# A two-layer graph kernel: attention rounds in another order, odd adjacency rows spread over two rounds, TensorE's steps written out

## The chip, the cores and the metric

One core of a Trainium2 chip runs the whole kernel. The metric is the device time of one execution in microseconds. Times of single instructions come from one profiled execution, counted from the start of its span.

## What is computed

There are 3327 nodes with 512 features each, and a 0/1 adjacency `adj` of 3327 x 3327 (int32). Layer 0 is an attention layer with 4 heads of 128 features, and layer 1 averages over neighbours:

```python
h = max(layernorm(x), 0)
hh = (h @ W).reshape(N, 4, 128)
s = attn_self[i] + attn_neigh[j]            # per head
score = leaky(s * adj, 0.2), where adj > 0, else -9e15
x = x + softmax_j(score) @ hh               # layer 0
h = max(layernorm(x), 0)
keep = the first 64 neighbours of each row
nb = (keep @ h) / max(count, 1)
out = x + leaky(h @ W_line.T + b_line) + where(count > 0, leaky(nb @ W_nb.T + b_nb), 0)
```

## The kernel before, in words

Nodes are split by parity into even and odd ones; each parity has Q = 13 tiles of 128 nodes, so NT = 26 tiles in all. Five engines run programs of their own, written out by hand and tied by semaphores. Every order below is therefore the order of the source.

**Stage A** normalises the rows of x, forms the product with W, and brings in the even rows of the adjacency. Adjacency rows travel in units: 128 rows times one of two column halves (7 and 6 column tiles). For each unit SP issues a DMA into `adj_i`, ScalarE casts int32 to uint8 (`cast`, L640) into `adj8_a` or `adj8_b`, TensorE transposes the 7 or 6 tiles (`half`, L1141) into a PSUM bank, and VectorE copies them to the resident transposed adjacency `adjT` (`copy_half`, L819). There are 26 even units and 26 odd ones.

**The attention rounds** follow. A round (h, c) handles head h and the 13 destination tiles of parity c. It has 26 steps, one for each source tile. For a step VectorE makes the weights P = max(R, word) * adjT (`p_step`, L909, one instruction of 128 x 1664), and TensorE multiplies them with the source tile's features: 13 destination tiles times 3 matmuls of 129 columns (L1238, L1240, L1241), 39 matmuls a step. P has two buffers. `p_step` for a step waits until TensorE has finished the step two before.

The features of a source tile are held as a high and a low part in 16 bits. ScalarE makes the high part (`kh_high`, L689), VectorE the low one (`kh_low`, L902), once per head and tile. At the end of a round VectorE forms the denominators (`denominators`, L943 to L953), and ScalarE scales and copies the 13 results out of PSUM (`normalise`, L707): first the two banks that all rounds share (`s_evs`), then the three that the round has to itself (`s_ev`). The next round may run the first 27 matmuls of its step 0 before the shared banks are free.

The order of the rounds is (0,0), (0,1), (1,0), (1,1), (2,0), (2,1), (3,0), (3,1). They are called rounds 0 to 7 below, in either kernel by the place in its own order. Round 0 needs even rows of the adjacency alone, and all 26 odd units come in during it, one per step (`adj_half` before each step, `copy_half` after it). Round 1 needs odd rows. Between rounds 0 and 1 VectorE works through `counts` (L917 to L930, small instructions on the neighbour counts) and 13 `kh_low` of head 1. Rounds 1 to 5 each carry 13 `kh_low`. Their first one stands behind `p_step` of step 1 and waits for a `kh_high`, which on ScalarE stands behind the 13 `normalise`. In rounds 6 and 7 TensorE waits before its first matmul for every `normalise` of the round before (L1264). Those two rounds also carry the transposes of the layer-1 weights (`w_row`, L1282): before steps 18 to 23 of round 6 and before steps 18 and 19 of round 7. Round 7 has `x1_variance` (L975 to L806) on VectorE after step 22.

TensorE's steps are in a hardware loop (`pe.Fori`) of two steps per turn. In rounds 1 to 5, 11 turns of each round run in it, and in rounds 6 and 7 8 turns each; the rest is written out. VectorE's and ScalarE's rounds are written out already.

On SP's queue the broadcast rows R of round 1 (`load_r`) stand behind all odd units, and `W_nb` behind them. GpSimd clears the padding rows of the last odd units (L570) before SP may load them.

**Afterwards** come layer 1's dense products (`stage_c2`) and the neighbour sums (`stage_d`, L1348), which the diff leaves alone.

Of the kernel before, what the change touches and what calls it, by code (L numbers as in the profile page):

```python
# [47 lines left out]
ds = bass.ds  # L48


def gnn_two_layers(nc, x, adj, W, a_self, a_neighs, W_nb, b_nb, W_line, b_line, out):
# [29 lines left out]
    UNITS = 2 * NT  # L81
    assert sum(HB) == Q and H * FH == C == 512 and N % 2 == 1
# [25 lines left out]
    with ExitStack() as ctx:  # L108
# [26 lines left out]
        adj_i = view(flat_slots[:, 0, :], 0, NP, dt=I32)  # L135
# [74 lines left out]
        top = sb("top", [P, H + 1], F32)  # L210
        topa = sb("topa", [P, H + 1], F32)
# [24 lines left out]
        def acc(c, m):  # L236
            return ps[:, BANKS[c][m // TPB], (m % TPB) * FA:(m % TPB + 1) * FA]
# [7 lines left out]
        def kh_at(h, L):  # L245

            return h * NT + (L % Q * 2 + L // Q if h == 0 else L) + 1
# [164 lines left out]
        def _(sp):  # L412
# [5 lines left out]
            def load_adj(i, b, g):  # L418

                c0, c1 = HC[g]  # L420
                for r0, r1 in ROWS if is_last(i, b) else [(0, P)]:
                    sp.dma_start(adj_i[r0:r1, c0:c1], node_rows(adj, i, b, c0, c1, r0, r1)) \
                      .then_inc(s_adj[g], HALVES)
# [21 lines left out]
            def load_r(h, c):  # L445
                sp.dma_start(R[:, c, :], r_flat[:, ds(h * NP + c * CW, CW)].to_broadcast([P, CW])) \
                  .then_inc(s_R[c], HALVES)
# [26 lines left out]
            with sp.Fori(1, H) as h:  # L474
                for c in range(2):
                    sp.wait_ge(s_p, (h * 2 + (c - 1)) * NT)
                    load_r(h, c)
            sp.wait_ge(s_p, (2 * H - 1) * NT)
# [52 lines left out]
        def _(pool):  # L531
# [36 lines left out]
            for g, (c0, c1) in enumerate(HC):  # L568
                pool.wait_ge(s_cast, UNITS - 3 + g)
                nc.gpsimd.memset(adj_i[P - 32:P, c0:c1], 0).then_inc(s_apad, 1)  # L570
                pool.wait_ge(s_apad, g + 1)
            pool.wait_ge(s_ctop, 1)
            nc.gpsimd.partition_all_reduce(topa[:, H:H + 1], top[:, H:H + 1], P, bass.bass_isa.ReduceOp.max) \
# [40 lines left out]
        def _(act):  # L614
# [15 lines left out]
            def cast(i, g, b, dst):  # L630
# [9 lines left out]
                nc.scalar.activation(dst[:, c0:c1], adj_i[:, c0:c1], ACT.Copy, scale=float(EDGE),  # L640
# [62 lines left out]
            def normalise(h, c, banks, done):  # L703

                for b in banks:
                    for m in range(b * TPB, min(b * TPB + TPB, Q)):
                        ins = nc.scalar.activation(slots[:, h, c * Q + m, 0:FH], acc(c, m)[:, 0:FH], ACT.Copy,  # L707
                                                   scale=den[:, m:m + 1])
                    ins.then_inc(done, 1)

            def shared_banks(h, c):
                act.wait_ge(s_rden, h * 2 + (c + 1))
                normalise(h, c, range(OWN, NB), s_evs)

            def all_banks(h, c):
                shared_banks(h, c)
                normalise(h, c, range(OWN), s_ev)
# [3 lines left out]
            for i in range(Q):  # L721
                for s in range(2):
                    cast(i, s, 1, adj8_b)
                    if i * 2 + s + AHEAD < NT:
                        kh_high(0, kh_order(i * 2 + s + AHEAD))
            for L in range(Q):
                kh_high(1, L)
            all_banks(0, 0)
            for L in range(Q, NT):
                kh_high(1, L)  # L730
            for h in range(1, H - 1):
                all_banks(h - 1, 1)
                act.wait_ge(s_pe, 2 * h * NT)
                for L in range(Q):
                    kh_high(h + 1, L)
                all_banks(h, 0)
                for L in range(Q, NT):
                    kh_high(h + 1, L)
            all_banks(H - 2, 1)
            for c in range(2):  # L740
                if c == 1:
                    all_banks(H - 1, 0)
                for t in range(2 * LATE, NT):
                    g = w_row_at(c, t - 2)
                    if g is not None:
                        act.wait_ge(s_wt, g + 1)
                        nc.scalar.activation(w_part(W_ROWS[g][0], 0, W_ROWS[g][1]),
                                             ps[:, w_bank(g), :].rearrange("p (o n) -> p o n", o=KT), ACT.Copy,
                                             scale=WS).then_inc(s_wtc[0], 1)
                    if c == 1 and t == NT - 2:  # L750
                        std_(0, 0, LN_A)
# [31 lines left out]
            shared_banks(H - 1, 1)  # L783
# [11 lines left out]
        def _(dve):  # L795
# [21 lines left out]
            def copy_half(i, g, b, offset, of, to):  # L817
                dve.wait_ge(of, i * 2 + (offset + g + 1))
                nc.vector.tensor_copy(adjT16[:, HS[g]:HS[g] + HB[g], ds((i + b * Q) * P, P)],  # L819
                                      psw[:, 6 + g, 0:HB[g] * P].rearrange("p (j i) -> p j i", i=P)).then_inc(to, 1)  # L820
# [84 lines left out]
            def p_step(h, c, i, s, first=False):  # L905
                step = h * (2 * NT) + i * 2 + (c * NT + s)
                if not first:
                    dve.wait_ge(s_pe, step - 1)
                nc.vector.scalar_tensor_tensor(out=Pt[:, s, :], in0=R[:, c, :],  # L909
                                               scalar=words[:, 1, h, ds(i + s * Q, 1)],  # L910
                                               in1=adjT[:, ds(i, 1), c * CW:(c + 1) * CW, s].rearrange("p a n -> p (a n)"),
                                               op0=ALU.max, op1=ALU.mult).then_inc(s_p, 1)

            def counts():

                dve.wait_ge(s_cast, UNITS)
                nc.vector.tensor_tensor(rcnt[:, :], cnt2[:, :, 0], cnt2[:, :, 1], ALU.add).then_inc(s_cn, 1)  # L917
                dve.wait_ge(s_cn, 1)
                nc.vector.tensor_scalar(empty[:, :], rcnt[:, :], 0.0, None, ALU.is_equal).then_inc(s_cn, 1)
                nc.vector.tensor_scalar(some[:, :], rcnt[:, :], 0.0, None, ALU.is_gt).then_inc(s_cn, 1)  # L920
                nc.vector.tensor_reduce(top[:, H:H + 1], rcnt[:, :], AX_X, ALU.max).then_inc(s_ctop, 1)
                dve.wait_ge(s_ctop, 1)
                dve.wait_ge(s_cn, 3)
                nc.vector.tensor_scalar(rcnt[:, :], rcnt[:, :], float(EDGE), float(EDGE * NEIGH), ALU.max, ALU.min) \
                  .then_inc(s_cn, 1)
                dve.wait_ge(s_cn, 4)
                nc.vector.reciprocal(rcnt[:, :], rcnt[:, :]).then_inc(s_cn, 1)
                dve.wait_ge(s_cn, 5)

                nc.vector.tensor_scalar(rcnt[:, :], rcnt[:, :], EDGE / (EDGE_F8 * YS), None, ALU.mult).then_inc(s_cn, 1)  # L930

            def denominators(h, c):

                rnd = h * 2 + c
# [5 lines left out]
                first_bank = BANKS[c][0]  # L940
# [5 lines left out]
                for m0, m1 in ((FULL, FULL + TPB), (FULL + TPB, Q)):  # L946
                    bank = BANKS[c][m0 // TPB]
# [8 lines left out]
            def normalise(h, c, b):  # L956

                for m in range(b * TPB, min(b * TPB + TPB, Q)):
                    ins = nc.vector.tensor_scalar(
                        slots[:, ds(h, 1), c * Q + m, 0:FH].rearrange("p a f -> p (a f)"),  # L960
                        acc(c, m)[:, 0:FH], den[:, m:m + 1], None, ALU.mult)
# [19 lines left out]
            def round_(h, c, before, with_adj=False, with_w=False):  # L981

                if with_adj:
                    dve.wait_ge(s_rbc, NRB)
                else:
                    dve.wait_ge(s_R[c], h * HALVES + c * HALVES)
                for i in range(Q):
                    for s in range(2):
                        t = i * 2 + s
                        if with_adj:  # L990
                            kh_low(0, i + s * Q)
                        p_step(h, c, i, s, first=with_adj and i == 0)
                        if t == 0 and before is not None:
                            denominators(*before)
                        if with_adj and t:
                            copy_half(*prv(i, s), 1, UNITS_A, s_g, s_gev)
                        if s == 1 and h < H - 1 and not with_adj:
                            kh_low(h + 1, i + c * Q)
                        if with_w:
                            g = w_row_at(c, t - 1)  # L1000
                            if g is not None:
                                w_low(g)
                            if c == 1 and t == NT - 4:
# [374 lines left out]
```

## Time and profile before

| | |
|---|---|
| Median of 3 runs | 1122.54 us (1122.41 to 1124.09) |
| The profiled execution: time, span | 1124.64 us, 1122.8 us |
| TensorE, busy share of the span | 95% |
| VectorE | 64% |
| ScalarE | 22% |
| GpSimd | 9% |
| Mean granted TensorE clock | 0.988 |

Matmuls overlap in the pipeline and their ends are modelled, so TensorE's busy share says little about its pace. The pace is read from the distance between the starts of two matmuls. Where several engines take turns, the chain of waits tells who ended last.

### The profile page before, as it was taken

How to read it: one execution, taken by the hardware profiler on the slowest of the kernel's cores; microseconds unless marked ns; L12 is line 12 of the kernel's file. 1: busy time of each engine (PE TensorE's matmuls, PEld its weight loads, DVE VectorE, ACT ScalarE, POOL GpSimd, SP SyncE). 2: the span in 40 equal slices, each digit the busy share in tenths (PEclk: the TensorE clock that was granted, in tenths of full speed). 3: DMA queues.
4: the chain of work that ended last, by engine and by line, in shares of the span. 5: the costliest groups of instructions: out<-in, count | busy, mean ns of one | idle time of the engine just before them, and what ended most of it. 6: DMA issues, size and time to landing. Idle time of an engine off the chain costs nothing.

```text
span 1122.8 us, 26860 instructions
## 1 busy us (share of the span) xinstructions
PE 1062.6 (95%) x11386; PEld 767.4 (68%) x11386; DVE 715.8 (64%) x956; ACT 251.4 (22%) x509; POOL 106.5 (9%) x97
## 2 busy tenths in 40 slices
PE   7999888699999999999898999999999999999998
PEld 5565688699898989999898984555544444444443
DVE  5787687688888888888687888788622111121212
ACT  6788565410202020100101013333300000000000
POOL 2333000100000000000000004444300000000000
PEclk8999999899999999999999999999999999999999
DMA  7887577600000000000000002222121111111111
GB/s 234 297 286 261 177 251 269 207 1 0 32 0 32 0 31 0 32 0 3 28 1 30 0 30 94 94 93 94 59 73 38 57 38 57 38 57 38 54 40 38
DMA packets 30397, 88.76 MB, mean 79 GB/s; under 512 B 3232, under 2 KB 5392, under 8 KB 30347
## 3 DMA queue, kind: packets, MB, share of 16 engines
q1 hardware_dynamic: 26603, 81.23, 21.6%
q10 hardware_dynamic: 3744, 6.82, 1.6%
q8 instruction: 36, 0.59, 0.2%
q14 instruction: 14, 0.11, 0.0%
HBM read 74.36 MB, written 13.68 MB: 78 GB/s over the span
## 4 chain that ended last, share of the span: by engine, by line
PE 79%; DMA 10%; ACT 4%; DVE 4%; issue 3%; SPq 0%; ACTq 0%; POOL 0%; DVEq 0%
PE ps L1348 26%; PE ps L1240 12%; PE ps L1238 12%; PE ps L1241 11%; DMA slots<-in_adj_dram 9%; PE ps L1155 5%; PE ps L1154 5%; PE ps L1156 5%; ACT slots L707 2%; PE ps L1134 1%; DVE work L909 1%; ACT work L640 1%; ACT aux L640 1%; PE ps L1141 0%; DVE slots L902 0%
## 5 line engine op out<-in xcount | busy, mean ns | idle before, releaser
L909 DVE SCALAR_TENSOR_TENSOR work<-work,words,adjT 128x1664 f32<-128x1664 f32 x208 | 405.4, 1952 | 68.3 <-PE ps L1241 65.9
L1348 PE MATMUL ps<-slots,adjT 128*128 128x512 f16 x1352 | 294.6, 379 | 0.0
L1238 PE MATMUL ps<-slots,work 128*128 (+1 forms) x1352 | 241.7, 221 | 13.6 <-ACT slots L707 9.2
L1238 PE MATMUL ps<-work 128*128 (+1 forms) x1352 | 242.6, 221 | 9.1 <-DVE work L909 8.8
L1348 PEld LDWEIGHTS ps<-slots,adjT 128*128 128x128 fp8e4 x1352 | 130.0, 96 | 164.5
L1240 PE MATMUL ps<-work 128*128 (+1 forms) x1352 | 240.8, 225 | 0.0
L1241 PE MATMUL ps<-work 128*128 (+1 forms) x1352 | 240.2, 220 | 0.0
L1240 PE MATMUL ps<-slots,work 128*128 (+1 forms) x1352 | 240.0, 225 | 0.0
L1241 PE MATMUL ps<-slots,work 128*128 (+1 forms) x1352 | 239.5, 220 | 0.0
L1112 DVE SCALAR_TENSOR_TENSOR work<-ps,rcnt,work 128x512 f32<-128x512 f32 x26 | 19.5, 750 | 232.2 <-PE ps L1348 232.2
L1238 PEld LDWEIGHTS ps<-slots,work 128*128 128x128 bf16 x1352 | 133.1, 98 | 17.6 <-issue 13.0
L1238 PEld LDWEIGHTS ps<-work 128*128 128x128 bf16 x1352 | 133.4, 99 | 12.8 <-issue 9.4
L1241 PEld LDWEIGHTS ps<-work 128*128 128x128 f16 x1352 | 136.0, 101 | 0.0
L1241 PEld LDWEIGHTS ps<-slots,work 128*128 128x128 f16 x1352 | 135.9, 101 | 0.0
L1240 PEld LDWEIGHTS ps<-work 128*128 128x128 bf16 x1352 | 133.5, 99 | 1.8
L1240 PEld LDWEIGHTS ps<-slots,work 128*128 128x128 bf16 x1352 | 133.3, 99 | 1.8
L707 ACT ACTIVATE slots<-ps,den 128x128 f32<-128x128 f32 x95 | 25.4, 402 | 290.2 <-DVE den L953 290.2
L579 POOL TENSOR_TENSOR slots<-work,slots 128x512 f32 (+1 forms) x26 | 30.8, 1185 | 457.0 <-ACT slots L707 390.9
L1154 PE MATMUL ps<-aux,work 128*128 128x512 f16 x156 | 59.4, 381 | 1.5 <-DVE work L825 1.5
L1156 PE MATMUL ps<-aux,work 128*128 128x512 f16 x156 | 59.5, 381 | 0.0
L1155 PE MATMUL ps<-aux,work 128*128 128x512 f16 x156 | 59.4, 381 | 0.0
L640 ACT ACTIVATE aux<-slots 128x1792 uint8<-128x1792 int32 (+1 forms) x26 | 41.4, 1593 | 36.0 <-DMA slots<-in_adj_dram 35.8
(136 smaller groups left out, 1100.7 us busy)
## 6 DMA issues: line engine op xcount, KB each, us to landing
slots<-in_adj_dram SPq DMA_DIRECT2D x25, 896.0 KB, 4.6
slots<-in_adj_dram SPq DMA_DIRECT2D x25, 767.5 KB, 5.4
z_rows<-work ACTq DMA_DIRECT2D x26, 256.0 KB, 2.0
work<-z_rows SPq DMA_DIRECT2D x26, 256.0 KB, 2.7
aux<-in_x_dram SPq DMA_DIRECT2D x25, 256.0 KB, 4.0
work<-in_x_dram SPq DMA_DIRECT2D x25, 256.0 KB, 2.7
out_dram<-work SPq DMA_DIRECT2D x25, 256.0 KB, 2.0
work<-r_rows SPq DMA_DIRECT2D x7, 832.0 KB, 4.2
```

The lines of the kernel that those rows point to most:

```text
L579: nc.gpsimd.tensor_tensor(o, by_head(x_c2[s]), o, ALU.add).then_inc(s_xo, 1)
L640: nc.scalar.activation(dst[:, c0:c1], adj_i[:, c0:c1], ACT.Copy, scale=float(EDGE), accum_out=cnt2[:, ds(i + b * Q, 1), g]).then_inc(s_cas ...
L707: ins = nc.scalar.activation(slots[:, h, c * Q + m, 0:FH], acc(c, m)[:, 0:FH], ACT.Copy, scale=den[:, m:m + 1])
L909: nc.vector.scalar_tensor_tensor(out=Pt[:, s, :], in0=R[:, c, :], scalar=words[:, 1, h, ds(i + s * Q, 1)], in1=adjT[:, ds(i, 1), c * CW:(c ...
L1112: nc.vector.scalar_tensor_tensor(out=dt_[:, s, :], in0=ps[:, s, :], scalar=rcnt[:, ds(L, 1)], in1=bnb, op0=ALU.mult, op1=ALU.add).then_inc ...
L1154: nc.tensor.matmul(dst, x_hi, w_hi, start=(k == 0), stop=False)
L1155: nc.tensor.matmul(dst, x_hi, w_lo, start=False, stop=False)
L1156: return nc.tensor.matmul(dst, x_lo, w_hi, start=False, stop=(k == KT - 1))
L1238: nc.tensor.matmul(acc(c, m), p_hi, high, start=(fst and m % TPB == 0), stop=False, skip_group_check=True)
L1240: nc.tensor.matmul(acc(c, m), p_hi, low, start=False, stop=False, skip_group_check=True)
L1241: ins = nc.tensor.matmul(acc(c, m), p_lo, high, start=False, stop=lst, skip_group_check=True)
L1348: ins = nc.tensor.matmul(ps[:, s, :], edges, y16[:, 0:H, j // 2 + j % 2 * Q, part, :], start=(j == 0 and part == 0), stop=(j == NT - 1 and ...
```

## The change

The rounds run in the order (0,0), (1,0), (0,1), (1,1), (2,0), (2,1), (3,0), (3,1). Rounds 0 and 1 need even rows only. Thirteen odd units come in during each of them, before fixed steps. So that they have room beside the results of round 0, the first half's buffer moves to `aux` from the third pair on, and the second half's lies behind round 0's results. Each unit is transposed into banks that the current round doesn't use.

`kh_low` of heads 0 and 1 stands before each `p_step` of rounds 0 and 1, with `kh_high` four ahead. For heads 2 and 3 one half runs in the round before (3 and 5, after odd steps) and one half in the head's own first round (4 and 6, before even steps), and TensorE waits for the part of each tile. `counts` is split in two: the even half before round 0, the odd half after step 13 of round 2. The weight transposes of round 6 move to round 2, and the wait for all `normalise` moves from the start of the round to the first weight transpose. R of round 1 is loaded ahead of the third pair of odd units; R of round 2 is loaded after round 0, and `W_nb` after the last cast. TensorE's rounds have no hardware loop any more.

```diff
+    MOVED = 2
+    ORD = [(0, 0), (1, 0), (0, 1), (1, 1)] + [(h, c) for h in range(2, H) for c in range(2)]
+    ODD_AT = [[1 + u * 22 // 12 for u in range(Q)], [3 + u * 19 // 12 for u in range(Q)]]
...
+        ODD_BANK = [6, 2]
...
# SP
-            with sp.Fori(1, Q - 1) as i:
+            for i in range(1, Q):
+                if i == MOVED:
+                    sp.wait_ge(s_rout, HALVES)
+                    sp.wait_ge(s_low, 1)
+                    sp.wait_ge(s_ks, 1)
+                    load_r(1)
                 for g in range(2):
                     stage_b_adj(i, g)
-            for g in range(2):
-                stage_b_adj(Q - 1, g)
-            sp.wait_ge(s_rout, HALVES)
-            load_r(0, 1)
+            sp.wait_ge(s_p, NT)
+            load_r(2)
+            sp.wait_ge(s_cast, UNITS)
...
# ScalarE
+            for r in range(2):
+                if r == 1:
+                    all_banks(0)
+                for t in range(NT):
+                    u = odd_unit(r, t)
+                    if u is not None:
+                        cast(u // 2, u % 2, 1, adj8_b)
+                    if r * NT + t + AHEAD < 2 * NT:
+                        h, n = divmod(r * NT + t + AHEAD, NT)
+                        kh_high(h, kh_order(n))
+            all_banks(1)
+            for t in range(2 * LATE, NT):
+                w_high(2, 0, t)
+            for r in range(3, ROUNDS):
+                all_banks(r - 1)
+                h, c = ORD[r]
+                if c and h < H - 1:
+                    act.wait_ge(s_pe, RND[h - 1, 1] * NT + NT)
+                    for n in range(NT):
+                        kh_high(h + 1, kh_order(n))
...
# VectorE
+                for t in range(NT):
+                    if r < 2:
+                        kh_low(r, kh_order(t))
+                    if r in (4, 6) and t % 2 == 0:
+                        kh_low(r // 2, kh_order(Q + t // 2))
+                    p_step(r, t)
+                    if t == 0 and r:
+                        denominators(r - 1)
+                    if t and odd_unit(r, t - 1) is not None:
+                        odd_copy(r, odd_unit(r, t - 1))
+                    if r in (3, 5) and t % 2:
+                        kh_low((r + 1) // 2, kh_order(t // 2))
+                    if r == 2 and t == Q:
+                        counts(1)
...
# TensorE
+            def step(r, t):
...
+                pe.wait_ge(s_p, r * NT + t + 1)
+                if c == 0:
+                    pe.wait_ge(s_ml, h * NT + t + 1)
...
+            def round_(r):
+                if r == 1:
+                    pe.wait_ge(s_gev, UNITS_A + Q)
+                if r == 2:
+                    pe.wait_ge(s_gev, UNITS)
+                if r >= 2:
+                    pe.wait_ge(s_ev, (r - 1) * OWN)
+                group = {2: 0, ROUNDS - 1: 1}.get(r)
+                for t in range(NT):
+                    u = odd_unit(r, t)
+                    if u is not None:
+                        if r == 1 and u == Q:
+                            pe.wait_ge(s_ev, OWN)
+                        adj_half(u // 2, u % 2, 1, adj8_b, ODD_BANK[r])
+                    g = None if group is None else w_row_at(group, t)
                     if g is not None:
-                        w_row(g)
-                    step(h, c, t // 2, t % 2)
+                        w_row(r, g)
+                    step(r, t)
...
-            pe.wait_ge(s_wnb, HALVES)
-            pe.wait_ge(s_wl[0], HALVES)
-            round_(H - 1, 0, with_w=True)
```

## Rows read from the trace of the kernel before

**Rows 1.** The page's 40 equal slices: TensorE, its granted clock, DMA's GB/s.
```profile
PE   7999888699999999999898999999999999999998
...
PEclk8999999899999999999999999999999999999999
...
GB/s 234 297 286 261 177 251 269 207 1 0 32 0 32 0 31 0 32 0 3 28 1 30 0 30 94 94 93 94 59 73 38 57 38 57 38 57 38 54 40 38
```
**Rows 2.** Windows: us, each engine's busy time (instructions), granted clock, DMA, GB/s.
```profile
534.20:545.00 10.80, 6.43 (x83) 6.21 (x80) 4.55 (x7) 3.47 (x13) 0.00 (x0) 0.84 0.14 53
...
670.80:1122.80 452.00, 442.95 (x2081) 203.35 (x2080) 174.91 (x345) 54.33 (x106) 65.97 (x51) 1.00 0.18 61
```
**Rows 3.** Chain of waits in round 0: start, us, what.
```profile
127.55 4.49 DMA slots<-in_adj_dram
...
134.02 4.49 DMA slots<-in_adj_dram
...
201.29 5.67 DMA slots<-in_adj_dram
```
**Rows 4.** TensorE in order of time, round 0: start, us, line, operation, count.
```profile
128.10 0.22 PE L1238 MATMUL ps<-work 128*128 128x129 f16 x1
...
130.34 0.50 PE L1141 MATMUL ps<-ident_b,aux 128*128 128x128 bf16 x6
130.68 0.22 PE L1238 MATMUL ps<-work 128*128 128x129 f16 x1
```
**Rows 5.** The same view: round 1, and step 1 of round 2.
```profile
233.06 0.23 PE L1238 MATMUL ps<-work 128*128 x1
...
274.94 0.23 PE L1238 MATMUL ps<-work 128*128 x1
...
283.99 0.22 PE L1241 MATMUL ps<-work 128*128 128x129 f16 x1
...
286.86 0.23 PE L1238 MATMUL ps<-slots,work 128*128 128x129 f16 x1
```
**Rows 6.** VectorE in order of time, round 0 and the start of round 2.
```profile
130.79 1.95 DVE L909 SCALAR_TENSOR_TENSOR work<-work,words,adjT 128x1664 f32<-128x1664 f32 x1
132.66 0.55 DVE L819 COPY adjT<-ps 128x768 uint16<-128x768 uint16 x1
133.12 0.35 DVE L902 SCALAR_TENSOR_TENSOR work<-slots,Kj,work 128x129 f16<-128x129 f32 x1
133.39 1.95 DVE L909 SCALAR_TENSOR_TENSOR work<-work,words,adjT 128x1664 f32<-128x1664 f32 x1
...
288.65 0.35 DVE L902 SCALAR_TENSOR_TENSOR work<-slots,Kj,work 128x129 f16<-128x129 f32 x1 [1.84 <-ACT work L689]
```
**Rows 7.** TensorE between rounds 5 and 6, and the end of round 7.
```profile
534.27 0.22 PE L1241 MATMUL ps<-work 128*128 128x129 f16 x1
538.86 0.22 PE L1238 MATMUL ps<-slots,work 128*128 128x129 f16 x1 [4.37 <-ACT slots L707]
...
602.71 0.22 PE L1241 MATMUL ps<-slots,work 128*128 128x129 f16 x1
...
653.30 0.60 PE L1282 MATMUL ps<-ident,work 128*128 128x128 f32 x4
653.74 0.22 PE L1238 MATMUL ps<-slots,work 128*128 128x129 f16 x1
...
663.90 0.23 PE L1238 MATMUL ps<-slots,work 128*128 128x129 f16 x1 [0.99 <-DVE work L909]
...
670.58 0.22 PE L1241 MATMUL ps<-slots,work 128*128 128x129 f16 x1
```
**Rows 8.** The page's DMA queues and issues (KB each, us to landing).
```profile
q8 instruction: 36, 0.59, 0.2%
...
out_dram<-work SPq DMA_DIRECT2D x25, 256.0 KB, 2.0
...
work<-r_rows SPq DMA_DIRECT2D x7, 832.0 KB, 4.2
```

More of the change, by code:

```diff
@@ L473, in _ @@
             load_w_line(0)
[L474 to L478, printed above, removed]
+            for r in range(3, ROUNDS):
+                sp.wait_ge(s_p, (r - 1) * NT)
+                load_r(r)
+            sp.wait_ge(s_p, (ROUNDS - 1) * NT)
             load_w_line(1)
@@ L709, in normalise, with shared_banks, all_banks @@
                     ins.then_inc(done, 1)
[L711 to L717, printed above, removed]
+            def shared_banks(r):
+                act.wait_ge(s_rden, r + 1)
+                normalise(r, range(OWN, NB), s_evs)
+            def all_banks(r):
+                shared_banks(r)
+                normalise(r, range(OWN), s_ev)
@@ L719, in _, with w_high @@
+            def w_high(r, group, t):
+                g = w_row_at(group, t - 2)
+                if g is not None:
+                    act.wait_ge(s_wt, g + 1)
+                    nc.scalar.activation(w_part(W_ROWS[g][0], 0, W_ROWS[g][1]),
+                                         ps[:, w_bank(g), :].rearrange("p (o n) -> p o n", o=KT), ACT.Copy,
+                                         scale=WS).then_inc(s_wtc[0], 1)
             act.wait_ge(s_rt, 1)
             nc.scalar.activation(r_T, ps[0:H * NT, 1, 0:P], ACT.Copy).then_inc(s_rtc, 1)
[L721 to L739, printed above, removed]
@@ L914, in counts @@
[L914 to L930, printed above, removed]
@@ L935, in denominators @@
+            def denominators(rnd):
+                c = ORD[rnd][1]
+                dve.wait_ge(s_cn, 6 * (c + 1))
                 FULL = OWN * TPB
@@ L979, in x1_variance, with odd_copy @@
                 variance(i, s, LN_A, lambda i, s: tile_of(slots, i + s * Q))
-            def round_(h, c, before, with_adj=False, with_w=False):
-                if with_adj:
+            def odd_copy(r, u):
+                copy_half(u // 2, u % 2, 1, UNITS_A, s_g, s_gev, bank=ODD_BANK[r])
+            def round_(r):
+                if r == 0:
                     dve.wait_ge(s_rbc, NRB)
                 else:
[L986 to L1003, printed above, removed]
-                                x1_variance(0, 0)
-                if with_adj:
-                    copy_half(Q - 1, 1, 1, UNITS_A, s_g, s_gev)
-                    counts()
-                    for L in range(Q):
-                        kh_low(1, L)
-                    dve.wait_ge(s_gev, UNITS)
-                    dve.wait_ge(s_cn, 6)
@@ new lines, in round_ @@
+                    dve.wait_ge(s_R[r % 2], (r + 1) // 2 * HALVES)
+                if r == 2:
+                    dve.wait_ge(s_gev, UNITS)
+                for t in range(NT):
[12 more added lines that the diff above has]
+                        counts(1)
+                    if r in (2, ROUNDS - 1):
+                        g = w_row_at(0 if r == 2 else 1, t - 1)
+                        if g is not None:
+                            w_low(g)
+                    if r == ROUNDS - 1 and t == NT - 4:
+                        x1_variance(0, 0)
@@ L1013, in _ @@
+            counts(0)
             dve.wait_ge(s_hmc, 1)
             dve.wait_ge(s_gev, UNITS_A)
[L1015 to L1016 removed]
+            for r in range(3):
+                round_(r)
             dve.wait_ge(s_ctopa, 1)
[L1018 to L1022 removed]
@@ L1023, in _ @@
-            round_(H - 1, 0, (H - 2, 1), with_w=True)
-            round_(H - 1, 1, (H - 1, 0), with_w=True)
+            nc.vector.tensor_scalar(flag[:, :], topa[:, H:H + 1], topa[:, H + 1:H + 2], float(EDGE * NEIGH), ALU.max,
+                                    ALU.is_gt).then_inc(s_flag, 1)
+            for r in range(3, ROUNDS):
+                round_(r)
             coefs(0, 0, LN_A)
@@ L1057, in _ @@
                 dve.wait_ge(c_gev, UNITS)
-            denominators(H - 1, 1)
-            normalise(H - 1, 1, 0)
+            denominators(ROUNDS - 1)
+            normalise(ROUNDS - 1, 0)
             hT_low(0, 0, LN_A)
-            normalise(H - 1, 1, 1)
-            normalise(H - 1, 1, 2)
+            normalise(ROUNDS - 1, 1)
+            normalise(ROUNDS - 1, 2)
             x1_variance(0, 1)
@@ L1149, in adj_half @@
                     pe.wait_ge(s_gev, u - 1)
-                half(g, src).then_inc(s_g, 1)
+                half(g, src, bank).then_inc(s_g, 1)
             def split_product(dst, x_hi, x_lo, w_hi, w_lo, k):
@@ L1226, in _ @@
             pe.wait_ge(s_rtc, 1)
-            def step(h, c, i, s):
-                fst, lst = early(i) and s == 0, is_last(i, s)
-                pe.wait_ge(s_p, h * (2 * NT) + i * 2 + (c * NT + s + 1))
-                high, low = (M16[h % 2][:, ds(i + s * Q, 1), part, :].rearrange("p a f -> p (a f)") for part in range(2))
+            def step(r, t):
+                h, c = ORD[r]
+                i, s = t // 2, t % 2
+                fst, lst = t == 0, t == NT - 1
+                pe.wait_ge(s_p, r * NT + t + 1)
+                if c == 0:
+                    pe.wait_ge(s_ml, h * NT + t + 1)
+                high, low = (M16[h % 2][:, i + s * Q, part, :] for part in range(2))
```

180 lines of the change are left out of this document (86 added, 94 removed).

## The prediction, made before the changed kernel was run

> **What bounds the kernel now.** I read the 40 slices first. TensorE is full from slice 8 on, but at 6 to 8 tenths in slices 4 to 7, where DMA moves up to 269 GB/s [rows 1]. So I asked the chain of waits for that stretch, round 0. It is a loop of one load and one cast: a load of an odd unit, the cast that frees its buffer, the next load. A pair of units takes 134.02 - 127.55 = 6.5 us, and the last one lands at 206.96 [rows 3]. The reader is to see that TensorE is not in this chain until the last unit. Then I read TensorE in order of time. The distance between starts tells its pace, and a larger distance is a gap: where a loop turns [rows 5], and at the ends of rounds [rows 5, 7]. VectorE's starts tell how near it comes [rows 6].
>
> From there to the end of round 7 TensorE sets the time. A written-out step takes 39 x 57.6 ns = 2.25 us: 274.94 to 283.99 are 155 distances and one loop gap [rows 5]. A turn of two steps takes (274.94 - 233.06) / 9 = 4.65 us [rows 5], 0.15 more than two such steps.
>
> **The sum.** I take each round from its last matmul to the last of the next. Before: round 0 starts at 128.10 [rows 4], round 1 ends at 283.99 [rows 5], round 5 at 534.27, round 6 at 602.71, round 7 at 670.58 [rows 7]. So rounds 0 and 1 take 155.9, rounds 2 to 5 on average 62.57 each, round 6 68.44, round 7 67.87.
>
> *What a round of 62.57 holds:* 26 x 2.25 = 58.5; 11 turns x 0.15 = 1.65; the boundary; and a stall behind it. The boundary is the second step's late start: 286.86 - 283.99 = 2.87, less one step and one distance, 0.56 [rows 5]. VectorE waits there for the denominators' end and makes P of step 1 after it. What is left, 1.86, agrees with the 1.84 us that the first `kh_low` waits for a `kh_high` behind 13 `normalise` [rows 6]; P of step 2 is queued behind it, and TensorE waits for that.
>
> *Adjacency over two rounds.* At 6.5 us a pair [rows 3] 26 units need 85 us. Rounds 0 and 1 now offer 127 us, so the loads fall behind TensorE's work. R of round 1 goes ahead of the third pair and costs SP's queue one 4.2 us landing [rows 8], with 8 steps, 18 us, until that pair is wanted. In round 0 TensorE does 58.5 and 13 transposes: six tiles take 130.68 - 130.34 = 0.34 [rows 4], seven I estimate at 0.40, in all 4.8. VectorE does 26 times a P (132.66 - 130.79 = 1.87) and a `kh_low` (0.27), and 13 copies (0.46 for six tiles [rows 6], some 0.53 for seven), 55.6 + 6.5 = 62.1. That is 1.2 less than TensorE's 63.3, so TensorE leads, barely. A unit's copy (0.5) falls in the step that its transposes (0.37) lengthened. Bounds for what leaks out: 0, or 0.13 in 26 steps, 3.4; I take 0.4, as the P buffers let one late step be made up. Round 0: 63.7. Round 1: the same, with 0.56 for the boundary and 0.27 for a `kh_low` ahead of P of step 1: 64.5. Ahead of the first cast of round 1 ScalarE has round 0's results (4.4, the idle that they left [rows 7]) and three `kh_high` (an estimate: 0.35 each, as a `kh_low` [rows 6]); with the cast and its issue (6.5 - 4.5 = 2.0 [rows 3]) 7.5, against three steps and the boundary, 7.3: at most 0.2 late, inside the bounds above. The idle 5 us and the half clock between rounds 0 and 1 (slice 7 has clock 8 [rows 1]) go. Together 128.2, saved **27.7**.
>
> *Counts.* The even half runs where VectorE waits for R, at no cost; without that cover it would be 1.3. The odd half stands behind P of step 13 in round 2, with P of step 14 queued behind it. The nearest row is `x1_variance`, which stands in the same place in round 7 and left TensorE idle for 0.99 [rows 7]. The bounds are 0 and 1.3; I take 0.9.
>
> *Weight transposes* move from round 6 to round 2, six of 653.74 - 653.30 = 0.44 [rows 7], 2.6 us. `W_nb` lands before its use: it may start when the last cast is done, at step 22 of round 1, 50 us earlier.
>
> *Round by round*, with 58.5 and the boundary's 0.56 in each, 59.1: round 2 adds 0.9 and 2.6, 62.6, **0.0** saved. Rounds 3 and 5 keep the stall (their first `kh_low` is behind P of step 1 as before, its `kh_high` behind 13 `normalise`): 61.0, saved 1.6 each, **3.2**. Rounds 4 and 6 have no `kh_high` to wait for. An extra `kh_low` before P of step 0 may delay it by 0.2, hidden, as the shared banks are late anyway. 59.1 each: saved 3.5 in round 4 and 9.3 in round 6, **12.8**. In round 6 the wait for all `normalise` before its first matmul goes, 538.86 - 534.27 = 4.59, and the step behind it at the clock's lower level (0.84 over the window [rows 2], matmuls 0.11 apart). Round 7 keeps its `x1_variance` (1.1) and two weight transposes (0.9): 61.1, saved **6.8**.
>
> The end of round 7 comes at 128.1 + 128.2 + 62.6 + 122.0 + 118.2 + 61.1 = 620.2 instead of 670.6, that is 50.4 earlier. The 452 us behind it stay [rows 2]. The profiled execution took 1124.64, 2.1 above the median; 1124.6 - 50.4 = 1074.2, and from the median 1122.5 - 50.4 = **1072**, which I give.
>
> The Trainium skill, "Runtime: NRT & Kernel Launch", section on instruction fetch mechanics, says that a taken branch breaks the sequential prefetch when its target is outside the window, and then costs a DMA fetch. By that rule each of the 71 turns would cost at least one landing, of 2.0 us in the shortest row [rows 8], and writing them out would save some 140 us. The row says 0.15 a turn, so the body lies within the window, and 10.6 us is what the loops cost.
>
> **Rivals.** *A, the forecast*, with leaks between its bounds: 1070 to 1077.
>
> *B, rounds 0 and 1 aren't TensorE's.* VectorE's 62.1 is within 1.2 of TensorE's 63.3. If semaphore latency adds 0.1 to each of VectorE's 65 instructions in such a round, that is 6.5 - 1.2 = 5.3 a round, or 1082. A late last unit (GpSimd's clearing, then 5.67 us of landing [rows 3]) costs about as much. Against it: in round 0 VectorE starts without idle time between P, copy and `kh_low` [rows 6].
>
> *C, the change doesn't do what it says at later boundaries.* If every boundary kept the 1.86 stall (a `kh_low` or a bank released late), rounds 1, 2, 4, 6 and 7 would add 9.3: 1081. Against it: no `kh_high` is left to wait for there.
>
> *D, slower: TensorE's written-out stream isn't fetched in time.* It grows to 208 x 78 = 16,224 instructions. The source before holds some 9,000 written TensorE instructions; with 0.59 MB in 36 packets [rows 8] that is about 65 bytes each and 16.4 KB, 250 instructions or 3.2 steps, a packet. In a loop nothing was fetched; now a packet must come every 7.3 us while adjacency loads fill the queues in rounds 0 and 1. A hole of 2.0 us, the shortest landing [rows 8], per packet would cost 65 x 2.0 = 130, giving 1202. It decides the sign from 50.4 / 65 = 0.8 us a packet. Against it: steps 24 and 25 of a round and stage D's matmuls are written out and keep their distance.
>
> The same section of the Trainium skill says that instructions stream in blocks of 16 KiB, and that crossing a block is mostly hidden; the packets' size agrees, and that would leave D at nothing.
>
> **Chances.** A 0.78, B 0.09, C 0.06, D 0.07, of which 0.03 slower than before and 0.01 the same. The likeliest gives 1072. For 8 in 10 the range must hold A and part of B and C: 1067 (no leak, counts free, a stall of 3 and 5 partly gone) to 1083. A measurement can tell 0.2%, about 2.2 us, from no change. Faster 0.95, same 0.01, slower 0.04.
>
> **What would show it.** In the changed profile: PE at 9 in slices 5 to 8 and the clock at 9; round 0 from 128 to about 192 and round 1 to about 256; DMA near 130 GB/s there in place of 260; no gap at a turn; an idle of 1.8 before the first `kh_low` in rounds 3 and 5 only; no 4.4 us idle behind L707 in rounds 6 and 7; q8 with about 0.5 MB more. Wrong it would be if VectorE's P were late throughout rounds 0 and 1, if matmul distances showed holes at regular steps, or if the stretch after round 7 changed.

## The result, and the profile after

The changed kernel takes 1074.63 us in the median (1073.23 to 1075.88), and the kernel before took 1123.32 beside it. The ratio is 0.9566, with a 95% interval of 0.9549 to 0.9583: 48.7 us less, where 50.4 were forecast from the sum. The profiled execution took 1075.88, and its span is 1074.1. When the changed kernel was run again (in the experiments), one of its six executions was slow, 1201.14 us at a granted clock of 0.852, and it is left out of the median given there.

First the page's 40 slices after, to be set beside [rows 1], and the queue that brings the instructions, beside [rows 8].

```profile
PE   6999899999999999999999989999999999999998
...
PEclk9999999999999999999999989999999999999999
...
GB/s 227 295 289 281 167 215 163 158 218 99 2 34 3 2 34 2 34 2 34 2 31 2 2 99 99 90 96 78 54 64 40 56 43 40 59 40 42 57 40 39
...
q8 instruction: 82, 1.34, 0.5%
```

TensorE is full from slice 5 on, in place of slice 8. The adjacency's traffic has spread out to slice 8 at 158 to 218 GB/s. Instructions come to 1.34 MB in place of 0.59. Slice 23, where the clock falls to 8, is new; nearly all of it lies behind round 7.

Windows over rounds 0, 1 and 2 and over all that follows round 7 (columns as in [rows 2]):

```profile
127.80:192.60 64.80, 64.80 (x1100) 64.80 (x1101) 62.70 (x65) 26.92 (x48) 0.00 (x0) 0.97 0.56 188
192.60:256.60 64.00, 63.43 (x1101) 63.07 (x1098) 63.07 (x68) 31.51 (x61) 2.97 (x2) 1.00 0.61 190
256.60:319.00 62.40, 61.67 (x1041) 61.01 (x1038) 55.48 (x45) 7.06 (x19) 0.37 (x1) 1.00 0.05 17
620.40:1074.10 453.70, 444.64 (x2084) 203.89 (x2081) 174.83 (x345) 54.33 (x106) 65.96 (x51) 0.99 0.18 61
```

VectorE is busy for 62.7 and 63.1 of 64.8 and 64.0 us in rounds 0 and 1, so it is a little nearer to TensorE than the sum, with its 62.1, had it. The granted clock of round 0 is 0.97, not 1.00. The rounds, each from end to end (the end is taken as 0.25 us before the first instruction of the denominators starts, as that one starts at 284.24 in the trace before, behind the last matmul at 283.99; round 0 counts from its first matmul):

| round | before | forecast | after |
|---|---|---|---|
| 0 | 93.3 | 63.7 | 64.80 |
| 1 | 62.58 | 64.5 | 64.02 |
| 2 | 62.61 | 62.6 | 62.42 |
| 3 | 62.55 | 61.0 | 60.89 |
| 4 | 62.54 | 59.1 | 59.06 |
| 5 | 62.59 | 61.0 | 60.88 |
| 6 | 68.44 | 59.1 | 59.06 |
| 7 | 67.87 | 61.1 | 61.53 |
| behind round 7 | 452.2 | 452 | 453.65 |

In the kernel before, the 93.3 includes what VectorE did between rounds 0 and 1, and round 1 is counted from behind it. Round 7 ends at 620.45, forecast 620.2.

TensorE in order of time shows the gaps that are left (start, us, line, count, idle before and who ended it): the start of round 0, `counts` in round 2, the stall in round 3, the boundary to round 6, and round 7.

```profile
124.37 0.27 PE L1249 MATMUL ps<-ident,words 128*104 128x128 f32 x1
127.79 0.22 PE L1270 MATMUL ps<-work 128*128 128x129 f16 x1 [3.15 <-DVE work L935]
...
128.66 0.31 PE L1270 MATMUL ps<-work 128*128 128x129 f16 x1
128.77 0.32 PE L1272 MATMUL ps<-work 128*128 128x129 f16 x1
...
289.38 0.23 PE L1270 MATMUL ps<-work 128*128 128x129 f16 x1 [0.54 <-DVE work L935]
...
325.96 0.23 PE L1270 MATMUL ps<-slots,work 128*128 128x129 f16 x1 [1.64 <-DVE work L935]
...
499.80 0.22 PE L1273 MATMUL ps<-work 128*128 128x129 f16 x1
500.01 0.22 PE L1270 MATMUL ps<-slots,work 128*128 128x129 f16 x1
...
566.68 0.23 PE L1270 MATMUL ps<-slots,work 128*128 128x129 f16 x1 [0.23 <-DVE work L935]
...
613.70 0.23 PE L1270 MATMUL ps<-slots,work 128*128 128x129 f16 x1 [0.99 <-DVE work L935]
```

Where the kernel before stood still for 4.37 us ahead of round 6 [rows 7], 0.21 us separate the two rounds' matmuls. Between 128.66 and 131.15 matmuls stand 0.11 us apart, which is the clock's lower level (1.2 GHz). The stretch begins 0.9 us after an idle of 3.15 us has ended. In the kernel before, an idle of 2.56 stood there, then odd unit 0's transposes, and the distance was 0.06 from the first matmul on.

### The profile page after: what moved, and what is told of

It is laid out like the page before. It is cut to its first block, busy times and chain, and to the rows that moved or that the text cites. A ratio compares the mean times of both kernels' runs of the same rounds, so it can differ in the third digit from the quotient of the medians.

```text
span 1074.1 us, 26149 instructions
## 1 busy us (share of the span) xinstructions
PE 1043.8 (97%) x11386; PEld 758.8 (71%) x11386; DVE 715.1 (67%) x963; ACT 251.1 (23%) x509; POOL 106.8 (10%) x97
## 3 DMA queue, kind: packets, MB, share of 16 engines
q8 instruction: 82, 1.34, 0.5%
## 4 chain that ended last, share of the span: by engine, by line
PE 89%; DMA 3%; DVE 3%; ACT 2%; issue 1%; SPq 0%; ACTq 0%; POOL 0%; DVEq 0%
PE ps L1364 27%; PE ps L1272 14%; PE ps L1270 14%; PE ps L1273 13%; PE ps L1182 5%; PE ps L1183 5%; PE ps L1184 5%; DMA slots<-in_adj_dram 3%; DVE work L935 2%; PE ps L1162 2%; PE ps L1169 1%; ACT slots L731 1%; ACT work L663 1%; DMA work<-in_L_gnn_a_neighs_dram 1%; PE ps L1221 0%
## 5 line engine op out<-in xcount | busy, mean ns | idle before, releaser
L1270 PE MATMUL ps<-work 128*128 128x129 f16 x1352 | 236.3, 220 | 5.9 <-DVE work L935 5.3
L1270 PE MATMUL ps<-slots,work 128*128 128x129 f16 x1352 | 235.2, 219 | 4.2 <-DVE work L935 3.4
L1272 PE MATMUL ps<-work 128*128 128x129 f16 x1352 | 236.3, 223 | 0.0
L1273 PE MATMUL ps<-work 128*128 128x129 f16 x1352 | 236.3, 219 | 0.0
L1272 PE MATMUL ps<-slots,work 128*128 128x129 f16 x1352 | 235.2, 223 | 0.0
L1273 PE MATMUL ps<-slots,work 128*128 128x129 f16 x1352 | 235.0, 218 | 0.0
L1140 DVE SCALAR_TENSOR_TENSOR work<-ps,rcnt,work 128x512 f32<-128x512 f32 x26 | 19.5, 751 | 232.2 <-PE ps L1364 232.2
L618 POOL TENSOR_TENSOR work<-work,slots 128x512 f32<-128x512 f32 x26 | 37.1, 1429 | 83.2 <-DVE work L1110 83.2
```

The source lines that it names most:

```text
L618: nc.gpsimd.tensor_tensor(by_head(zo[:, s, :]), by_head(zl[:, s, :]), tile_of(slots, i + s * Q), ALU.add).then_inc(s_zo, 1)
L1270: nc.tensor.matmul(acc(r, m), p_hi, high, start=(fst and m % TPB == 0), stop=False, skip_group_check=True)
L1272: nc.tensor.matmul(acc(r, m), p_hi, low, start=False, stop=False, skip_group_check=True)
L1273: ins = nc.tensor.matmul(acc(r, m), p_lo, high, start=False, stop=lst, skip_group_check=True)
```

## Experiments

### Written-out steps alone, in the kernel before

```diff
-                    with pe.Fori(1, Q - 1) as i:
+                    for i in range(1, Q - 1):
...
-                with pe.Fori(1, LATE) as i:
+                for i in range(1, LATE):
```

> The kernel before with one edit: TensorE's rounds have no hardware loop. My theory: a turn costs 0.15 us, 71 turns lie on the path (round 0 is paced by adjacency loads), so 10.6 us go: 1112.7 from 1123.3, and the trace shows no distance over 0.09 us inside rounds 1 to 7 except at boundaries. Rival (instruction stream not fetched in time): holes at regular steps, the time equal or longer, 1123 or more. A sentence on the Trainium skill (Runtime: NRT & Kernel Launch, instruction fetch mechanics): if each turn had left the fetch window, some 140 us would go, to 983.

Measured: 1115.7 us, ratio 0.993 (0.9912 to 0.9948), 7.5 less. Rounds 2 to 5 take 60.8 in place of 62.57, 1.76 less each; round 1 takes 1.5, round 6 1.2 and round 7 0.7 less (42 of its matmuls stand 0.11 apart, in place of 31). That is 10.5 in the rounds, as forecast. Round 0, which the loads pace, began 1.0 later and took 1.6 longer in this execution, and so the span is only 8.1 shorter. Inside the rounds the distances run through where a loop turned before. Here they are 0.05 to 0.06, where the kernel before had one of 0.12 and one of 0.13 on either side of 233.06 [rows 5]:

```profile
232.94 0.22 PE L1240 MATMUL ps<-work 128*128 128x129 f16 x1
233.00 0.22 PE L1241 MATMUL ps<-work 128*128 128x129 f16 x1
233.06 0.22 PE L1238 MATMUL ps<-work 128*128 128x129 f16 x1
233.11 0.22 PE L1240 MATMUL ps<-work 128*128 128x129 f16 x1
```

So the loops cost 0.15 a turn, and rival D (a stream not fetched in time) falls: there is no hole at regular steps, here or in the changed kernel.

### The late wait alone, in the kernel before

```diff
-                pe.wait_ge(s_ev, (h * 2 + c) * OWN)
...
                     if g is not None:
+                        if t == 2 * LATE:
+                            pe.wait_ge(s_ev, (h * 2 + c) * OWN)
                         w_row(g)
```

> The kernel before with one edit: in rounds 6 and 7 TensorE waits for all results of the round before ahead of the first weight transpose (before step 18) in place of ahead of step 0. My theory: the gaps of 4.53 and 4.62 us become the usual 0.56, which is 8.0 less, and the two steps that ran at the clock's lower level (1.5 and 1.2 us lost) run at the higher: 10.7 less in all, 1112.6. Rival: the next wait (P of step 1 behind the denominators, or the shared banks) takes the place, and only the clock's part and little more goes: 1118 or more.

Measured: 1113.77 us, ratio 0.9911 (0.9894 to 0.9927), 9.5 less. Round 6 takes 62.88 in place of 68.44, and round 7 63.48 in place of 67.87: 9.95 in the two, and no matmul of theirs stands 0.11 apart any more. What is missing to the 10.7 expected is in the trace, ahead of round 7:

```profile
598.60 0.22 PE L1241 MATMUL ps<-slots,work 128*128 128x129 f16 x1
599.90 0.22 PE L1238 MATMUL ps<-slots,work 128*128 128x129 f16 x1 [1.09 <-DMA work<-in_L_gnn_W_line_dram]
```

The wait for the second half of `W_line` stood behind the removed one and came last as soon as that was gone. In the changed kernel it moved to the first weight transpose as well, so there it isn't seen. The clock's part held: the lower level came behind the long idle (4.37 us ahead of round 6), and it went with it.

### Short loads, in the kernel before

```diff
+                    if b:
+                        c1 = c0 + P
                     sp.dma_start(adj_i[r0:r1, c0:c1], node_rows(adj, i, b, c0, c1, r0, r1)) \
```

> The kernel before, but each odd adjacency unit loads 128 columns in place of 1792 or 1535 (the rest of the buffer keeps the even rows' values, so part of the input is left out); every cast, transpose, copy and wait stays. My theory: the transfer sets the 6.5 us of a pair in round 0. Without it VectorE leads there with 2.64 us a step, 68.7 for 26, and round 0 ends near 197 in place of 216.8; with the end of the half clock behind it some 22 less, 1101. Rival: the chain of casts, waits and clearing sets the pace, and the time stays at 1120 or above.

Measured: 1106.9 us, ratio 0.9854 (0.9834 to 0.9874), 16.3 less. Round 0 takes 73.8 in place of 93.3, 19.5 less. The window over it:

```profile
128.00:201.80 73.80, 69.27 (x1179) 69.07 (x1176) 72.31 (x97) 51.51 (x84) 3.33 (x3) 0.97 0.23 66
```

VectorE is busy for 72.3 of 73.8: it leads as soon as the transfers are short. So the transfers set the pace before, not the casts. I expected 22 less in all. The stretches at the lower clock level were no fewer: round 0 now has one at its start, and in round 6 47 matmuls in place of 31 stand 0.11 apart (69.24 in place of 68.44).

### All odd units back in round 0, in the changed kernel

```diff
-    ODD_AT = [[1 + u * 22 // 12 for u in range(Q)], [3 + u * 19 // 12 for u in range(Q)]]
+    ODD_AT = [list(range(NT)), []]
...
+                if odd_unit(r, NT - 1) is not None:
+                    odd_copy(r, odd_unit(r, NT - 1))
```

> The changed kernel with all 26 odd units back in round 0, one per step; order of the rounds, just-in-time low parts, split counts, late wait and written-out steps stay. My theory (spreading the loads is a part of its own): round 0 takes about 88 again in place of 64.7, round 1 loses its 4.8 of transposes, some 1.5 for the clock: 1074.6 + 23.3 - 4.8 + 1.5 = 1094.6. Rival (the new order and the split of counts bring the whole gain of rounds 0 and 1): 1075 to 1080.

Measured: 1096.32 us, ratio 0.975 (0.9729 to 0.977). Round 0 takes 91.5, round 1 59.32, and all later rounds are as in the changed kernel to 0.03. The window over round 0:

```profile
127.70:218.90 91.20, 75.51 (x1180) 73.53 (x1177) 69.07 (x78) 48.73 (x75) 2.96 (x2) 0.93 0.76 253
```

DMA is at 253 GB/s again, where the changed kernel has 188, and TensorE is busy for 75.5 of 91.2. The spans differ by 21.8: that is what spreading the units brings, and the new order is what allows it. With the new order but all units in round 0, rounds 0 and 1 take 150.8 together, 5.1 less than in the kernel before; 1.5 of that is round 1's loop.

### Every odd copy twice, in the changed kernel

```diff
             def odd_copy(r, u):
+                dve.wait_ge(s_g, u + UNITS_A + 1)
+                nc.vector.tensor_copy(...).then_inc(s_dup, 1)
+                dve.wait_ge(s_dup, u + 1)
                 copy_half(u // 2, u % 2, 1, UNITS_A, s_g, s_gev, bank=ODD_BANK[r])
```

> The changed kernel, but VectorE makes each of the 26 copies of an odd unit twice, the second after the first has ended. It measures by how much TensorE leads VectorE in rounds 0 and 1. Two copies cost VectorE 0.5 + 0.1 more per unit, 7.8 a round, 69.9 in place of 62.1 against TensorE's 63.3. My theory (TensorE leads by 1.2, late steps are made up only up to that): +6.6 a round, 13.2 in all, 1087.8. Rival 1 (VectorE is the bound already): the full 15.6, 1090.2. Rival 2 (the two P buffers and the step without a unit hide more than the sum says): +6 or less in all, 1081.

Measured: 1090.45 us, ratio 0.9706 (0.9673 to 0.9739). The median is 15.8 above the changed kernel's, near the full cost of rival 1, but the four times lie between 1086.23 and 1093.88 and can't decide it. The rounds can: they take 71.65 and 71.40 in place of 64.80 and 64.02, so 6.9 and 7.4 more, 14.2 in all. VectorE in order of time, a step with a unit; the columns as in [rows 6]:

```profile
150.67 1.95 DVE L936 SCALAR_TENSOR_TENSOR work<-work,words,adjT 128x1664 f32<-128x1664 f32 x1
152.53 0.62 DVE L1016 COPY adjT<-ps 128x896 uint16<-128x896 uint16 x1
153.19 0.62 DVE L845 COPY adjT<-ps 128x896 uint16<-128x896 uint16 x1
153.73 0.34 DVE L928 SCALAR_TENSOR_TENSOR work<-slots,Kj,work 128x129 f16<-128x129 f32 x1
153.99 1.94 DVE L936 SCALAR_TENSOR_TENSOR work<-work,words,adjT 128x1664 f32<-128x1664 f32 x1
```

The second copy adds 0.66 (seven tiles) or, by the same reading, 0.58 (six): 8.1 a round, of which the rounds grew by 6.9 and 7.4. So VectorE was not the bound before it (rival B), but the lead of TensorE is only 1.2 in round 0, a part of which runs at the lower clock level, and 0.7 in round 1.

### Odd unit 0 before step 0, in the changed kernel

```diff
-    ODD_AT = [[1 + u * 22 // 12 for u in range(Q)],
+    ODD_AT = [[0] + [1 + u * 22 // 12 for u in range(1, Q)],
```

> The changed kernel with the first odd unit before step 0 in place of before step 1, as in the kernel before. In the changed kernel TensorE is idle for 3.2 us ahead of step 0 and runs the next 3 us at the clock's lower level; in the kernel before the transposes stood in that gap, the idle was 2.6 and the clock stayed up. My theory: the transposes hide ahead of P of step 0 and the clock stays at its higher level, 1.7 us less: 1072.9. Rival (the lower level comes from something else, or the transposes push step 0 back): same within 0.5 us.

Measured: 1073.77 us, ratio 0.9561 (0.9541 to 0.9582), not to be told from the changed kernel. Round 0 takes 64.23 in place of 64.80: the transposes do hide, but the clock fell all the same. The matmuls stand 0.11 apart from the first on:

```profile
127.12 0.77 PE L1169 MATMUL ps<-ident_b,aux 128*128 128x128 bf16 x7 [2.56 <-ACT aux L663]
127.68 0.32 PE L1270 MATMUL ps<-work 128*128 128x129 f16 x1
127.79 0.32 PE L1272 MATMUL ps<-work 128*128 128x129 f16 x1
```

My theory falls in the form that I gave it. The idle is 2.56 here, as in the kernel before, where the clock stayed at its higher level.

### The low parts two steps later, in the changed kernel

```diff
-                        kh_low(r // 2, kh_order(Q + t // 2))
+                        kh_low(r // 2, kh_order(Q - 1 + t // 2))
+                    if r in (4, 6) and t == NT - 1:
+                        kh_low(r // 2, kh_order(NT - 1))
...
-                    if r in (3, 5) and t % 2:
-                        kh_low((r + 1) // 2, kh_order(t // 2))
+                    if r in (3, 5) and t % 2 and t > 1:
+                        kh_low((r + 1) // 2, kh_order(t // 2 - 1))
```

> The changed kernel, but in rounds 3 and 5 the first low part stands after step 3 in place of step 1 (one moves on to rounds 4 and 6). My theory: the stall of 1.8 us behind step 1 in these two rounds is the wait for a high part that ScalarE makes after 13 results; two steps later it is ready, and 3.7 us go: 1070.9. Rival (TensorE is held there by the banks or by P of step 2 itself): same within 1 us.

Measured: 1072.35 us, ratio 0.9553 (0.9531 to 0.9575). That interval overlaps the changed kernel's, but the rounds are plain: rounds 3 and 5 take 59.07 and 59.06 in place of 60.89 and 60.88, 3.64 in all, and every other round is the same to 0.01. VectorE at the start of round 3, in the changed kernel and then here:

```profile
319.89 1.95 DVE L935 SCALAR_TENSOR_TENSOR work<-work,words,adjT 128x1664 f32<-128x1664 f32 x1
323.69 0.35 DVE L927 SCALAR_TENSOR_TENSOR work<-slots,Kj,work 128x129 f16<-128x129 f32 x1 [1.84 <-ACT work L712]
```

```profile
321.62 1.95 DVE L935 SCALAR_TENSOR_TENSOR work<-work,words,adjT 128x1664 f32<-128x1664 f32 x1
323.98 1.95 DVE L935 SCALAR_TENSOR_TENSOR work<-work,words,adjT 128x1664 f32<-128x1664 f32 x1 [0.41 <-PE ps L1275]
325.85 0.35 DVE L927 SCALAR_TENSOR_TENSOR work<-slots,Kj,work 128x129 f16<-128x129 f32 x1
```

The idle of 1.84 before the first `kh_low` is gone, and VectorE waits for TensorE only.

### Both, and the gap ahead of round 0 filled

Both edits together:

> Both edits, unit 0 before step 0 and the low parts two steps later. My theory: the gains add up, 1.7 + 3.7 = 5.4 less, 1069.2. Rival: only one of them holds, 1071 to 1073.

Measured: 1073.4 us, ratio 0.9548 (0.9526 to 0.957), with a span of 1067.5 in the profiled execution, which was the fastest of the five. The median doesn't show what that trace shows: round 0 takes 62.81, all at the clock's higher level, although the idle ahead of it is 2.56 again, and rounds 3 to 6 take 59.06.

The same idle thus gave either level. So I filled the gap with transposes, with the changed kernel itself run beside it on the same chip:

> The changed kernel as it is, so that the next two can be set beside it on the same chip. Both theories: a span near 1073; rounds 1 to 7 of the same lengths as in its first trace to 0.05 us; round 0 between 62.8 (clock at its higher level throughout) and 64.8 (some 25 matmuls at the lower level at its start).

```diff
             pe.wait_ge(s_hmc, 1)
+            for _ in range(44):
+                nc.tensor.transpose(psb[:, 3, 0:P], ident_b[:, :], ident_b[:, :])
             pe.wait_ge(s_rbc, NRB)
```

> The changed kernel with 44 transposes of the identity into a free bank in the 3.2 us in which TensorE waits ahead of step 0 of round 0. My theory: the lower clock level at the start of round 0 comes from this idle time, so with it filled no matmul of round 0 runs at 0.11 us distance, round 0 takes 63.0 instead of 64.8, and the time is 1.4 to 1.8 less than the changed kernel beside it. Rival (the level falls for another reason, such as the light work before the gap): some 25 matmuls at the lower level remain, and the time is the same.

> All three edits: unit 0 before step 0, the low parts of rounds 3 and 5 two steps later, 44 filling transposes ahead of step 0. My theory: round 0 takes 62.8, rounds 3 to 6 59.06 each, and the span is 5.6 under that of the changed kernel beside it, near 1067.5. Rival (what is gained ahead of round 0 comes back elsewhere): a span of 1069 or more.

| | median us | ratio to before, 95% interval | round 0 |
|---|---|---|---|
| changed kernel again | 1074.97 | 0.9568 (0.9547 to 0.9589) | 64.79 |
| gap filled | 1072.35 | 0.9531 (0.9515 to 0.9547) | 63.18 |
| all three edits | 1068.38 | 0.9502 (0.9482 to 0.9522) | 62.81 |

The start of round 0 with the gap filled, and the window over that round:

```profile
125.44 2.62 PE L1254 MATMUL ps<-ident_b 128*128 128x128 bf16 x44
128.86 0.22 PE L1272 MATMUL ps<-work 128*128 128x129 f16 x1 [0.79 <-DVE work L927]
```

```profile
128.90:192.10 63.20, 63.20 (x1101) 63.20 (x1102) 62.45 (x64) 26.77 (x48) 0.00 (x0) 1.00 0.57 192
```

The clock is 1.00 over the round, no matmul stands 0.11 apart, and the round is 1.6 shorter. The level held in both traces with the gap filled. The cleaner test is the first of them, as the 3.15 us idle that it shortens had lost the level in every trace that has it, while an idle of 2.56 had kept it more often than not. The version with all three edits is the fastest: 6.6 less than the changed kernel beside it, 1.6 in round 0's clock, 0.4 in its transposes and 3.6 in rounds 3 and 5; the rest, 1.0, is within what the medians vary.

### Without GpSimd's first addition, in the changed kernel

```diff
-            add_x(0, 0)
+            pool.wait_ge(s_x2[0], loaded(0, 0))
+            nc.gpsimd.memset(spare_a[:, :], 0.0).then_inc(s_xo, 1)
```

> The changed kernel without GpSimd's first addition of x to the layer's result (tile 0), which it makes at the start of round 7; a memset of one element a partition stands in its place, so tile 0 lacks its x. In all traces of the changed kernel round 7 takes 61.53 us, 0.4 more than the sum, and the P step beside this addition takes 2.4 us in place of 1.95. My theory: the addition slows the P step, by about 0.4, and TensorE waits for it: without it all P steps take 1.95 and round 7 takes 61.1. Rival (the step is late for another reason, such as the loads that run there): round 7 stays at 61.5.

Measured: 1075.68 us in its only run, in which round 0 took 65.88 with 45 matmuls 0.11 apart, so its total tells nothing of 0.4 us. The round does: round 7 takes 61.12, and no P step is longer than 1.95. GpSimd and VectorE of the changed kernel in order of time, and VectorE's same step without the addition:

```profile
563.35 1.53 POOL L602 TENSOR_TENSOR slots<-work,slots 128x512 f32<-128x512 f32 x1 [276.02 <-ACT slots L731]
...
564.25 4.24 DVE L935 SCALAR_TENSOR_TENSOR work<-work,words,adjT 128x1664 f32<-128x1664 f32 x2 [0.41 <-PE ps L1273]
```

```profile
565.70 1.95 DVE L936 SCALAR_TENSOR_TENSOR work<-work,words,adjT 128x1664 f32<-128x1664 f32 x1 [0.41 <-PE ps L1274]
```

The two P steps take 4.24 together, where 1.87 + 1.95 = 3.82 is usual, so the one beside the addition is 0.42 longer, 2.37. All the other rounds but round 0 are as in the changed kernel, so the addition is why.

## Why the prediction was right, and where it missed

*Adjacency over two rounds: right.* The loads left the path; all units in round 0 cost 21.8 more, and short loads took the old kernel's round 0 down by 19.5. Of the steps for rounds 0 and 1, "I take 0.4" for what leaks out was too much: with the clock up, round 0 took 63.18 against 63.3 without a leak. That TensorE leads "barely" is confirmed by the doubled copies, which measure 1.2 in round 0 and 0.7 in round 1, where the sum had 1.2. One sign was far off: DMA moves 188 and 190 GB/s in these rounds, not "near 130". The window 128.10 to 221.40 of the trace before has 255 GB/s, and the same bytes spread over 128.8 us in place of 93.3 make 185; the forecast of 130 is half of 260, and the loads are spread over 1.4 times the old round only, not twice.

*The start of round 0: missed.* The change moved odd unit 0's transposes from before step 0 to before step 1, and the sum gave that no price. They had followed an idle of 2.56 on TensorE; now the idle is 3.15, and some 25 matmuls ran at 0.11 in place of 0.06 in both traces of the unaltered changed kernel. With the gap filled the level held and the round is 1.6 shorter, so that much of the 64.80 is the clock's. "The clock at 9" in those slices was therefore too coarse a thing to look for: the slice shows 9 with 0.97 over the round.

*The boundaries and the stall: right.* 59.06 for a round with neither stall nor extra work was forecast as 59.1, and 60.89 as 61.0. The stall is the first `kh_low`, as the later low parts showed (3.64 us in rounds 3 and 5). VectorE idles before a first `kh_low` at 323.69 and 443.64 only, so rival C, a stall kept at the other boundaries, didn't come.

*Loops: right.* 0.15 a turn, 10.5 in the rounds. Rival D's holes didn't come. The stream was larger than forecast, 1.34 MB in 82 packets: 0.75 MB more than before, where "about 0.5 MB more" was expected, and it cost nothing that shows.

*Counts: mis-sized.* "I take 0.9"; TensorE was idle for 0.54, and the round is 0.7 longer than 59.06 and six transposes of 0.44 make. The forecast took nearly the whole 0.99 of `x1_variance`, which holds VectorE from 660.31 to 661.92 in the trace before, 1.6 us. The seven instructions of `counts` hold it from 286.26 to 287.38, only 1.1 us. Either idle is 0.6 shorter than the work.

*Round 7: missed by 0.4.* The sum had no term for GpSimd's addition. In the kernel before it ran at 607.14, when VectorE was waiting out the gap ahead of round 7. With that gap gone the two meet.

*"The 452 us behind it stay": missed by 1.4 in the profiled execution.* Two stretches of matmuls there ran at the lower level, where the trace before had one. It isn't the change: of the other traces of the changed kernel and its variants most have 452.0 to 452.4 behind round 7. The all-round-0 variant and the first one with two edits have 453.6. What decides it stayed open.

The errors of rounds 0, 1, 2 and 7 (1.1, -0.5, -0.2 and 0.4) and of the start cancel to 0.2 at the end of round 7, and that is luck. Summed from single measurements, the gain of some 50 us by the end of round 7 is 21.8 for spreading, 10.5 for the loops, and 11.1 for the late wait (10.0 measured, and 1.1 that `W_line`'s wait took away there). Some 7 are left. Three stalls of 1.86 fewer would be 5.6, and the rest would be the split of `counts` and the clock between rounds 0 and 1. That part was argued and not measured alone: the stall was measured in rounds 3 and 5 only, and no run splits `counts` by itself.

## What to carry to other kernels

When a long wait is removed, list what ran during it on the other engines: an addition on GpSimd that had been free met VectorE's critical step, and a load's wait that stood behind it came last. When work is moved, look at the idle time of TensorE that it used to end: here 3.15 us of it always lost the clock's higher level, and 0.79 kept it. And a stage that is paced by loads can be cured by reordering what needs the loaded data, until the loads have as much other work beside them as they take.

## What the runs showed of the hardware

The granted clock ahead of round 0 was not decided by the idle time alone. After 3.15 us of idle the level fell in each of the five traces that have it. After 2.56 it fell in two (the short loads, and unit 0 before step 0) and held in five, the kernel before among them. After 0.79 it held, in one trace. What decides it after 2.56 stays open.

A P step beside GpSimd's addition took 2.37 in place of 1.95 us, and the addition 1.53 in place of the 1.18 that it took at 607.14 in the kernel before. The Trainium skill, "SBUF — State Buffer", section on the two separate sides, says that VectorE instructions with two SBUF inputs and GpSimd instructions that read SBUF take a shared pair of ports by an exclusive lock, and that the later one blocks. The rows agree that they meet; by that rule P would have waited from 564.25 to the addition's end at 564.88 and taken 2.58 in all, 0.2 more than it did. The addition in turn began at 563.35, while the P step before it ran until 563.83; by the rule it would have waited for that and taken 1.66, and it took 1.53. The profile's times for GpSimd are rough, so these differences are small evidence against a full block.
